# Feed forward: a PSUM ring of four banks, maxima reduced from token pairs, second product two positions later

**Profiler page.** The page is one execution under the profiler, slowest core; times in us unless marked ns, Lnnn a source line. Parts: engine busy times, 40 slices in busy tenths (PEclk is TensorE's granted clock), DMA queues, the critical chain, the costliest instruction groups (busy, mean ns, idle before and its releaser), DMA issues.

```text
span 2637.9 us, 55015 instructions; the slowest of 8 cores (2620.6 to 2637.9 us)
## 1 busy us (share of the span) xinstructions
PE 2234.6 (85%) x17540; PEld 1276.1 (48%) x17540; DVE 1611.1 (61%) x3387; ACT 1870.8 (71%) x2471; POOL 625.0 (24%) x552
## 2 busy tenths in 40 slices
PE   4878888785688888997889999999986688888997
PEld 1434434343455555563445555555543455555563
DVE  2467787634877788772524545444444778877772
ACT  2567788742678777884459999999941677777885
POOL 2222222100033233334232222221100023333332
PEclk9989988897899999998899999999998889999999
DMA  7476676555001111003511000000327101111000
GB/s 211 160 216 201 200 223 210 183 175 210 33 9 49 49 49 41 33 33 111 161 49 34 18 18 18 18 2 2 97 85 258 41 9 49 49 49 41 33 33 32
DMA packets 103866, 230.26 MB, mean 87 GB/s; under 512 B 8226, under 2 KB 57508, under 8 KB 102564
## 3 DMA queue, kind: packets, MB, share of 16 engines
q1 hardware_dynamic: 103588, 226.75, 26.3%
HBM read 184.78 MB, written 41.94 MB: 86 GB/s over the span
## 4 chain that ended last, share of the span: by engine, by line
PE 50%; DVEq 14%; DVE 12%; ACT 9%; issue 8%; DMA 5%; POOL 2%; SPq 1%; ACTq 0%; POOLq 0%
PE f_y L1274 10%; PE f_h L1258 8%; PE s L668 7%; ACT PR L822 5%; PE o0b L690 4%; DVEq L1439 4%; PE m0b L628 4%; PE s L616 4%; PE s L757 3%; PE o1b L690 3%; DVEq L1429 3%; DVE T L1427 2%; PE m0a L628 2%; PE o2b L690 2%; ACT T L1324 2%
## 5 line engine op out<-in xcount | busy, mean ns | idle before, releaser
L822 ACT ACTIVATE PR<-s,LC 128x1024 bf16<-128x1024 f32 (+1 forms) x832 | 841.1, 1070 | 157.4 <-PE s L668 121.7
L1258 PE MATMUL f_h<-XQT,W1T 128*128 128x258 bf16 x4096 | 579.7, 290 | 148.3 <-DVE U L1430 135.1
L1258 PEld LDWEIGHTS f_h<-XQT,W1T 128*128 128x128 fp8e4 x4096 | 415.5, 103 | 329.9 <-issue 191.2
L1274 PE MATMUL f_y<-W2T,HQ 128*128 128x512 fp8e4 x2048 | 536.1, 391 | 22.8 <-ACT HQ L1357 15.5
L1390 POOL TENSOR_TENSOR HS<-HS,SB 128x1024 f32<-128x1024 f32 x128 | 325.3, 2570 | 320.4 <-ACT SB L1369 320.1
L1324 ACT ACTIVATE T<-f_h,CONVB,CONVP 128x256 f32<-128x256 f32 x512 | 285.6, 558 | 135.8 <-PE f_h L1258 131.1
L668 PE MATMUL s<-QT,KT 64*128 64x512 bf16 (+3 forms) x1664 | 325.9, 386 | 47.1 <-ACT PR L822 43.8
L1427 DVE SCALAR_TENSOR_TENSOR T<-f_h,CONVP,T 128x256 f32<-128x256 f32 x512 | 245.9, 480 | 190.1 <-ACT T L1324 164.4
L1274 PEld LDWEIGHTS f_y<-W2T,HQ 128*128 128x128 bf16 x2048 | 200.4, 100 | 211.4 <-issue 59.2
L1430 DVE SCALAR_TENSOR_TENSOR U<-f_h,CONVP,T 128x256 f32<-128x256 f32 x512 | 247.8, 484 | 40.8 <-issue 3.0
L1333 ACT ACTIVATE HS<-U 128x256 f32<-128x256 f32 x512 | 208.5, 408 | 46.0 <-DVE U L1430 45.9
(11 more groups left out here) (162 smaller groups left out, 2689.2 us busy)
## 6 DMA issues: line engine op xcount, KB each, us to landing
WU<-w SPq DMA_DIRECT2D x64, 512.0 KB, 5.2
AXIN<-w SPq DMA_DIRECT2D x44, 512.0 KB, 4.9
AXIN<-x SPq DMA_DIRECT2D x24, 512.0 KB, 6.4
WST<-wqkv SPq DMA_DIRECT2D x24, 512.0 KB, 7.8
AXIN<-xb SPq DMA_DIRECT2D x24, 512.0 KB, 4.9
W1T<-w1q SPq DMA_DIRECT2D x8, 1024.0 KB, 13.3
XIN<-xa SPq DMA_DIRECT2D x16, 512.0 KB, 5.7
W2T<-w2q SPq DMA_DIRECT2D x8, 1024.0 KB, 10.7
```

The lines of the kernel that those rows point to most:

```text
L822: s.activation(free_ap(PR, (n % PRING) * 1024 + r * 128, w), free_ap(SC[n % 2], r * 128, w), AF.Exp, scale=0.125, bias=LC[:, 28 + c % 2:29 ...
L1258: mm = t.matmul(g["f_h%d" % (n % 3)][:, 0:XW], W1T[:, d * DH + ch * 128:d * DH + (ch + 1) * 128], XQT[:, x0 + d * XW:x0 + (d + 1) * XW], s ...
L1274: mm = t.matmul(g["f_y%d" % (2 * k + half)][:], HQ[:, (m % QRING) * TCH + k * 128:(m % QRING) * TCH + (k + 1) * 128], W2T[:, ch * D + half ...
```

**Timings so far.**

- median of 3 runs: 2641.38 us (2637.84 to 2644.64)
- span of the profiled execution, slowest core: 2637.9 us
- all cores of that execution: 2620.6 to 2637.9 us
- PE busy over the span: 2234.6 us (85%)
- ACT busy: 1870.8 us (71%)
- DVE busy: 1611.1 us (61%)
- POOL busy: 625.0 us (24%)

**Task.**

```python
def act_quant(x):                      # one scale per token
    scale = 127.0 / clip(max(abs(x), axis=-1), 1e-05)
    return clip(round(x * scale), -128, 127) / scale
h = einsum('bsd,hd->bsh', act_quant(x), weight_quant(w1))   # first product
h = depthwise_conv1d(h, conv_w, conv_b)                     # 3 taps along the tokens
h = silu(h)
y = einsum('bsd,hd->bsh', act_quant(h), weight_quant(w2))   # second product
```

**Modification.** Three things, all in the feed forward. (1) The banks f_h become a ring of four that the first product, the transposes of the tokens, the transposed maxima and the spread scales take in turn; banks f_t and f_s are gone. (2) HS keeps four chunks interleaved in pairs of tokens; VectorE reduces each group of four chunks straight from HS with one absolute-value reduction over the four, and every fourth group once more over four such results. The ScalarE pass into AB and the running maximum are gone, and Silu, the multiplication and the last rounding use strided addresses. (3) Pieces of VectorE's and TensorE's work sit at other positions, the eviction of the second product is split over two positions, and LAG goes from 13 to 15.

```diff
-LAG = 13
+LAG = 15
+NHB = 4
+XTR_AT, MAXT_AT, ROW_AT = (14, 28), 7, 10
+def bank_turns():
+    at, turns = {}, [("t", 2)]
+    for p in range(POS):
+        uses = [("h", p)] if p < NS else []
+        j = prelude_at(p)
+        if j is not None and p % HC in XTR_AT:
+            uses.append(("t", j))
+        i = p // HC - 1
+        if 0 <= i < NTC and p % HC == MAXT_AT:
+            uses.append(("m", i))
+        if 0 <= i < NTC and p % HC == ROW_AT:
+            uses.append(("r", i))
+        for u in uses:
+            at[u] = len(turns)
+            turns.append(u)
+    return at, turns
+def turn_bank(at, u):
+    return (at[u] + NHB - 1) % NHB
...
 def ffn_pe(t, g, S):
+    def bank_free(u):
+        k = at[u] - NHB
+        if k < 0:
+            return
+        what, n = turns[k]
+        t.wait_ge(S[{"h": "conv", "t": "xcol", "m": "hdiag", "r": "hrow"}[what]], n + 1)
-        if n >= 3:
-            t.wait_ge(S["conv"], n - 2)
+        bank_free(("h", n))
...
-        if 0 <= i < NTC and p % HC == 6:
-            t.wait_ge(S["xcol"], min(TT, 2 * i + 5))
+        if 0 <= i < NTC and p % HC == MAXT_AT:
+            bank_free(("m", i))
             t.wait_ge(S["hmax"], i + 1)
...
-        if 0 <= i < NTC and p % HC == 9:
+        if 0 <= i < NTC and p % HC == ROW_AT:
+            bank_free(("r", i))
             t.wait_ge(S["hdiag"], i + 1)
...
 def ffn_act(s, g, S):
-            s.activation(HS[:, (n % RING) * TCH:(n % RING + 1) * TCH],
-                         g["U"][:, (n % URING) * TCH:(n % URING + 1) * TCH],
+            s.activation(free_ap(HS, (n % RING // 4) * 4 * TCH + 2 * (n % 4), [[8, TCH // 2], [1, 2]]),
+                         free_ap(g["U"], (n % URING) * TCH, [[2, TCH // 2], [1, 2]]),
                          AF.Silu).then_inc(S["silu"], 1)
-            if n % 4 == 3:
-                G = n // 4
-                s.wait_ge(S["silu"], n + 1)
-                if G:
-                    s.wait_ge(S["hamx"], G)
-                s.activation(g["AB"][:], HS[:, ((n - 3) % RING) * TCH:((n - 3) % RING + 4) * TCH],
-                             AF.Abs).then_inc(S["habs"], 1)
...
-            s.activation(g["HQ"][:, q0:q0 + 1024], HS[:, h0:h0 + 1024], AF.Identity,
+            s.activation(free_ap(g["HQ"], q0, [[TCH, 4], [2, TCH // 2], [1, 2]]),
+                         free_ap(HS, h0, [[2, 4], [8, TCH // 2], [1, 2]]), AF.Identity,
                          bias=g["MAG"][:, 1:2]).then_inc(S["hq"], 1)
...
 def ffn_pool(p_, g, S, SA=None):
-            p_.wait_ge(S["habs"], G + 1)
+            p_.wait_ge(S["hamx"], G + 1)
-            p_.tensor_tensor(free_ap(HS, h0, [[TCH, 4], [1, TCH]]),
-                             free_ap(HS, h0, [[TCH, 4], [1, TCH]]),
-                             free_ap(g["SB"], (i % 2) * TCH, [[0, 4], [1, TCH]]),
+            p_.tensor_tensor(free_ap(HS, h0, [[8, TCH // 2], [2, 4], [1, 2]]),
+                             free_ap(HS, h0, [[8, TCH // 2], [2, 4], [1, 2]]),
+                             free_ap(g["SB"], (i % 2) * TCH, [[2, TCH // 2], [0, 4], [1, 2]]),
                              OP.mult).then_inc(S["hm"], 1)
...
 def ffn_dve(v, g, S):
-            for k in range(2):
+            for k in (m % HC,):
                 for half in range(2):
...
-            v.wait_ge(S["habs"], G + 1)
-            if G % 8 == 0:
-                v.tensor_copy(AM[:], g["AB"][:]).then_inc(S["hamx"], 1)
-            else:
-                v.tensor_max(AM[:], AM[:], g["AB"][:]).then_inc(S["hamx"], 1)
-            v.drain()
+            v.wait_ge(S["silu"], 4 * G + 4)
+            v.tensor_reduce(free_ap(AM, 2 * (G % 4), [[8, TCH // 2], [1, 2]]),
+                            free_ap(HS, (4 * G % RING) * TCH, [[8, TCH // 2], [1, 2], [2, 4]]),
+                            AX.X, OP.max, apply_absolute_value=True).then_inc(S["hamx"], 1)
+            if G % 4 == 3:
+                v.drain()
+                half = G % 8 // 4
+                v.tensor_reduce(free_ap(g["AMH"], half * TCH, [[2, TCH // 2], [1, 2]]),
+                                free_ap(AM, 0, [[8, TCH // 2], [1, 2], [2, 4]]), AX.X, OP.max)
+                v.drain()
             if G % 8 == 7:
-                v.tensor_max(AM[:, 0:512], AM[:, 0:512], AM[:, 512:1024])
-                v.drain()
-                v.tensor_max(g["AMF"][:], AM[:, 0:256], AM[:, 256:512])
+                v.tensor_max(g["AMF"][:], g["AMH"][:, 0:TCH], g["AMH"][:, TCH:2 * TCH])
                 v.drain().then_inc(S["hmax"], 1)
...
-        if 0 <= i < NTC and p % HC == 7:
+        if 0 <= i < NTC and p % HC == MAXT_AT + 1:
...
-        if j is not None and p % 16 == 2:
+        if j is not None and p % 16 == 1:
             ffn_xstat(v, g, S, j)
-        if j is not None and p % 16 == 6:
+        if j is not None and p % 16 == 5:
             ffn_xscale(v, g, S, j)
-        if j is not None and p % 16 == 7:
+        if j is not None and p % 16 == 9:
             ffn_xround(v, g, S, j)
```

More of the change, by code:

```diff
@@ L56, in ffn_xin, with ffn_xtr @@
                 bass.AP(g["dr"][src].tensor, j * 128 * D, [[D, 128], [1, D]])).then_inc(S["ldx%d" % (j % 2)], 16)
-def ffn_xtr(t, g, S, j):
+def ffn_xtr(t, g, S, j, bank=3):
     t.wait_ge(S["xq"], j + 1)
-    if j:
+    if 0 < j < 3:
         t.wait_ge(S["xcol"], j)
     for c in range(DC):
-        i = t.transpose(g["f_t"][:, c * 128:(c + 1) * 128],
+        i = t.transpose(g["f_t%d" % bank][:, c * 128:(c + 1) * 128],
                         g["XQ"][:, (j % 2) * D + c * 128:(j % 2) * D + (c + 1) * 128],
@@ L77, in ffn_xln, with ffn_xev @@
                  bias=g["RS"][:, 2 + j % 2:3 + j % 2]).then_inc(S["xn"], 1)
-def ffn_xev(s, g, S, j):
-    XQT = g["XQT"]
+def ffn_xev(s, g, S, j, bank=3):
+    XQT, xt = g["XQT"], g["f_t%d" % bank]
     i = j // 2
@@ L86, in ffn_xev @@
     s.activation(free_ap(XQT, (i % 3) * DC * XW + 1 + (j % 2) * 128, [[XW, DC], [1, 128]]),
-                 free_ap(g["f_t"], 0, [[128, DC], [1, 128]]), AF.Copy)
+                 free_ap(xt, 0, [[128, DC], [1, 128]]), AF.Copy)
     if j % 2 == 0 and j:
         s.activation(free_ap(XQT, ((i - 1) % 3) * DC * XW + XW - 1, [[XW, DC], [1, 1]]),
-                     free_ap(g["f_t"], 0, [[128, DC], [1, 1]]), AF.Copy)
+                     free_ap(xt, 0, [[128, DC], [1, 1]]), AF.Copy)
     if j % 2 == 1 and j < TT - 1:
@@ L95, in ffn_xev @@
         s.activation(free_ap(XQT, ((i + 1) % 3) * DC * XW, [[XW, DC], [1, 1]]),
-                     free_ap(g["f_t"], 127, [[128, DC], [1, 1]]), AF.Copy)
+                     free_ap(xt, 127, [[128, DC], [1, 1]]), AF.Copy)
     s.drain().then_inc(S["xcol"], 1)
@@ L1245, in ffn_pe @@
     W1T, W2T, XQT, HQ = g["W1T"], g["W2T"], g["XQT"], g["HQ"]
+    at, turns = bank_turns()
+    def bank_free(u):
[4 more added lines that the diff above has]
+        t.wait_ge(S[{"h": "conv", "t": "xcol", "m": "hdiag", "r": "hrow"}[what]], n + 1)
     def first(n):
@@ L1253, in first @@
             t.wait_ge(S["ldw1_%d" % (ch // 8)], 16)
-        if n >= 3:
-            t.wait_ge(S["conv"], n - 2)
+        bank_free(("h", n))
         x0 = (i % 3) * DC * XW
         for d in range(DC):
-            mm = t.matmul(g["f_h%d" % (n % 3)][:, 0:XW],
+            mm = t.matmul(g["f_h%d" % turn_bank(at, ("h", n))][:, 0:XW],
                           W1T[:, d * DH + ch * 128:d * DH + (ch + 1) * 128],
@@ L1293, in ffn_pe @@
         j = prelude_at(p)
[L1294 to L1298, removed]
+        if j is not None and p % HC in XTR_AT:
+            bank_free(("t", j))
+            ffn_xtr(t, g, S, j, turn_bank(at, ("t", j)))
         i = p // HC - 1
-        if 0 <= i < NTC and p % HC == 6:
-            t.wait_ge(S["xcol"], min(TT, 2 * i + 5))
+        if 0 <= i < NTC and p % HC == MAXT_AT:
+            bank_free(("m", i))
             t.wait_ge(S["hmax"], i + 1)
             for k in range(NI):
-                mm = t.transpose(g["f_s"][:, k * 128:(k + 1) * 128],
+                mm = t.transpose(g["f_h%d" % turn_bank(at, ("m", i))][:, k * 128:(k + 1) * 128],
                                  g["AMF"][:, k * 128:(k + 1) * 128], g["CIDF"][:])
             mm.then_inc(S["hmaxt"], 1)
-        if 0 <= i < NTC and p % HC == 9:
+        if 0 <= i < NTC and p % HC == ROW_AT:
+            bank_free(("r", i))
             t.wait_ge(S["hdiag"], i + 1)
-            mm = t.matmul(g["f_s"][:, 256:512], g["ONES"][:], g["DG"][:],
+            mm = t.matmul(g["f_h%d" % turn_bank(at, ("r", i))][:, 0:256], g["ONES"][:], g["DG"][:],
                           start=True, stop=True)
@@ L1319, in ffn_act @@
     CW, CB = g["CONVP"], g["CONVB"]
+    at, _ = bank_turns()
     for p in range(POS + 1):
@@ L1324, in ffn_act @@
             s.activation(g["T0"][:, (p % 3) * TCH:(p % 3 + 1) * TCH],
-                         g["f_h%d" % (p % 3)][:, 0:TCH], AF.Identity,
+                         g["f_h%d" % turn_bank(at, ("h", p))][:, 0:TCH], AF.Identity,
                          scale=CW[:, (p % HC) * 3:(p % HC) * 3 + 1],
@@ L1362, in ffn_act @@
```

(49 more changed lines are left out.)

**Outcome.** The kernel now needs 2.8% less time.

| | before | after |
|---|---|---|
| median | 2640.07 us (4 runs, 2637.84 to 2644.64) | 2567.74 us (4 runs, 2564.49 to 2570.62) |
| span of the profiled execution | 2637.9 us | 2562.9 us |
| ratio after / before | | 0.9722 (95% interval 0.9706 to 0.9738) |

The kernel became 72 us faster. In some executions of a kernel the cores of one die show a lower granted clock and the time is 2 to 7% longer; all times here are medians of the others. First the engines' totals, from the page of the kernel after; in the table of before ScalarE has 1870.8 us and GpSimd 625.0.

A forecast was written before the change was run, and what follows sets the result against it. TensorE was taken to set the pace where both products run, held up by waits, and VectorE to limit the opening. Removing 62 us of waits, less 3 and 9, left 50: 2641 - 50 = 2591 us, likely 2557 to 2628.

The forecast's parts named there:

- the fourth bank: Blocks of both products: one bank more than three, which cover some six microseconds; credited jointly with shorter, spread pieces for 19 us.
- the spread pieces: Blocks of both products: VectorE's work in shorter pieces, spread out; credited jointly with the fourth bank for 19 us.
- ScalarE's relief: Four blocks of both products: 33.9 us of absolute values off ScalarE, 8.5 us a block, without a term in the sum.
- Bursts: Blocks of both products: VectorE's maxima, scale and rounding fall close together, longer than three banks cover, so TensorE waits.
- Waits in the blocks of both products: TensorE idles 28.7 us over four blocks; two thirds, 19 us in 128 positions, should go, 62 us over 418 positions.
- The opening, where VectorE limits, gives little: Opening of each feed forward: VectorE was taken to limit there, so little gain, with no figure given.
- 62 less 3 less 9: Both feed forwards: 62 us of waits removed, less 3 us for lag and 9 us for new waits, leaving 50 us.
- The cost of the lag: Feed forward: two more positions of lag cost some 3 us, an estimate.
- The new waits, put at 9 us,: Feed forward: VectorE, now busy for most of each block, gives some new waits, 9 us.
- The way to slower: Pair reduction takes 2.4 us instead of 1.2, blocks 71 us, ending about 2665 us; chance of slower by over 0.3%: 0.08.

**Why the time came inside the range and the cause was put wrongly.**

The prediction said 2591 us with a range of 2557 to 2628; 2567.74 us came, so a gain of 72 us where 50 were forecast. That the time lies in the range is in part luck: of what the prediction credited, the fourth bank brought 12 us and the spread pieces nothing, while ScalarE's relief, put at nothing, is worth about 26 us and the openings, put at little, gave 25 (one counted by cause, the other by place, so they overlap).

**The main cause.** The new maxima are it: put alone into the kernel before they took it to 2576.24 us, 61 of the 72 us. They work through two things. ScalarE loses a pass of 1.06 us every four positions: with that pass kept beside the new maxima the kernel took 2603.7 us, so it is worth about 26 us. The other 35 us (2638.73 us for the kernel before on that run's chip, less 2603.7) lie between VectorE, GpSimd and ScalarE: a maximum of two SBUF tiles took 1.22 us alone and 3.3 us beside GpSimd's multiplication, while the reduction takes 1.21; the multiplication itself fell from 2.57 to 2.01 us on average; and ScalarE's pass no longer waits for VectorE's maxima, for which it had stood 26.1 us in the kernel before (VectorE had waited for the pass only 4.6 us). How the 35 us divide among these was not separated.

**Bursts, a fourth bank and spread pieces: the attribution failed.** The prediction said that what VectorE gains is shorter pieces, spread out, and a fourth bank, and credited ScalarE's relief with nothing. The ring of four banks alone measured 2625.48 us, 12 us off. The moves with the later second product, alone, measured 2699.02 us, 62 us slower, and on top of new maxima and ring nothing (2566.28 us without them, 2567.74 with). The shorter pieces held, and by more than it could see: it read a mean of 1830 ns, which mixed maxima of 1.22 and 3.3 us, where the reduction takes 1.21. That VectorE gains little in sum was right: in four blocks the reductions took 48.5 us and the maxima 51.2.

**Waits in the blocks of both products: nearly right, by two errors.** The prediction took 19 us off TensorE's 28.7 us of waits in four blocks. Measured, the four blocks became 15.6 us shorter, but only some 9 us of that are waits: all of TensorE's gaps fell from 29.6 to 20.3 us, a third and not two thirds. Some 6 us are TensorE's own matmuls, the same 1600 in 241.4 instead of 247.6 us at a granted clock of 0.99 instead of 0.96, which the sum had left out. From the first store to the last, both feed forwards gained 48 us; the prediction's terms for that part, 62 less 3 less 9, gave 50.

**"The opening, where VectorE limits, gives little": the term that was mis-sized.** The two openings gave 25 us on the slowest core (175.3 to 165.9 and 179.0 to 163.0 us), which is about the whole difference to the forecast. VectorE did not limit there by its own work, of which it had 127 us in the second opening before and after: it stood idle 30.5 us of it waiting for ScalarE's first tap, and after the change 11.2 us. With the new maxima alone the second opening took 164.1 to 165.2 us on the eight cores, where the kernel before took 172.9 to 179.0, so most of its gain is theirs; the ring alone made it 169.3 to 172.6.

**The cost of the lag.** The 3 us estimated for two more positions were not seen: old positions and lag 13, with new maxima and ring, gave the same time. But the lag has a cost the prediction had not seen, and which the new maxima hide: a step of two shifts the rounding by half of a period of four positions, onto ScalarE's pass. Where that pass remains at lag 15, TensorE waits 73 to 90 us for the rounded tiles; with the pass beside the new maxima at lag 13 it waits 9.3 us. The lag was not changed by itself, so that it is the lag and not another of the moves is read from the order of ScalarE's passes and from these waits.

**The new waits, put at 9 us,** were there in kind: TensorE's wait for the eviction rose from 6.8 to 32.7 us over the kernel. With new maxima and ring but the eviction in one position it is already 16.1 us; the rest came with the moves, which evict the second half a position later while the second product of the next block waits for it. What these waits cost in time was not measured by itself.

**The way to slower** did not come: a reduction over pairs of tokens took 1.21 us, as the contiguous one, not 2.4.

**What to carry to other kernels.**

Before forecasting what a shorter list of passes brings, look at each group's shortest and longest instance, not its mean: a VectorE operation with two SBUF inputs that takes 1.22 us alone and 3.3 us beside GpSimd is a cost that a one-input form took away here (1.21 to 1.22 us in all 128 instances), and a pass on an engine that is 81% busy (ScalarE in the four blocks before, 223.7 of 277.2 us) can still be on the path. When pieces repeat every few positions, a shift of one of them has to be checked against the others modulo that period; here moves with a shift of two in a period of four cost 62 us while the old pass was there, more than a bank ring gave. Look at the opening of a pipeline by its own waits: in the second opening before, VectorE was busy 127 of 179 us and still waited 30.5 us for ScalarE, which was busy less (117 us).

**What the runs showed of the hardware that was not expected.**

- GpSimd's multiplication of 128x1024 floats was faster with the pair addresses, 1992 to 2026 ns in all 128 instances, than with rows of 256, 2338 ns at its shortest (2357 in the middle, 3357 at most). The eight multiplications of the last block before, when VectorE has no maximum left to take, took 2342 to 2374 ns, so one that no maximum disturbs became 0.34 us shorter too; what in the addresses does it was not tried.
- ScalarE paid for the strides, a little: Silu 428 ns instead of 408, the last rounding 1226 ns instead of 1151.
- TensorE's granted clock in the four blocks went from 0.96 to 0.99 as its gaps shrank, in the second opening from 0.84 to 0.91. The sum of the gaps alone does not decide it: with the new maxima and ScalarE's pass kept, the eight cores had 27.0 to 28.7 us of gaps in the four blocks, hardly less than the 29.4 to 30.5 us before, and 0.98 to 0.99.
